# Expert h turned on VectorE through DRAM instead of on TensorE, and buffers for the last stage's own rows

### Which function is being tuned?

```python
x = x + tanh(g_xattn) * attention(layernorm(x), ctx)          # cross attention, wq wk wv wo
xn = layernorm(x)
shared = silu(xn @ W1s.T) * (xn @ W3s.T) @ W2s.T              # 704 wide
logits = xn @ Wg.T; topk_w, sel = top_k(softmax(logits), 4)   # 16 experts
h = silu(xn @ W1[e].T) * (xn @ W3[e].T)                       # 352 wide, for the 4 chosen experts
routed = sum over e of topk_w[e] * (h @ W2[e].T)
x = x + tanh(g_ffn) * (shared + routed)
```

### Which lines change?

h of an expert tile is stored to a DRAM buffer in four column groups of 96 (32 of each 128-column block), read back with each group on 32 partitions, and transposed in 32 x 32 blocks by VectorE; ScalarE and VectorE then split all of it from SBUF. W2's rows are put in the matching order beforehand. The down product is made three steps after the up product instead of two. In the last stage the own rows of the second half have four buffers of their own, and their loads are issued before the first stores. In the routing stage the first tile's transpose stands one step later, and `side_hot` is filled by four copies in another order.

```diff
@@ routing_phase @@
-            then(dve.tensor_copy(side_hot[:].rearrange(...), ...))
+            for g in range(QUAD):
+                then(dve.tensor_copy(side_hot[:, g, :].rearrange(...), ...))
...
-                16: (lambda: experts_first(dve), lambda: first_low(1)), 17: (lambda: first_low(2), lambda: first_low(3))}
+                16: (lambda: first_low(1), lambda: first_low(2)), 17: (lambda: experts_first(dve), lambda: first_low(3))}
@@ expert_phase @@
-    hf = [sb(f"hf{u}", [P, FF], F32) for u in range(2)]
+    hf = [sb(f"hf{u}", [P, QUAD * FT], F32) for u in range(2)]
+    hs, ht = sb("hs", [P, QUAD, FT], F32), sb("hT", [P, FC, P], F32)
+    h_d = mem["h"].rearrange("(u q p) c -> u q p c", u=2, p=P)
@@ sync @@
+        def turn_h(t, u):
+            sp.wait_ge(h_ready, t + 1)
+            sp.dma_start(h_d[u].rearrange("q p c -> p q c"), hf[u][:].rearrange("p (q c) -> p q c", c=FT)).then_inc(h_out, 16)
+            sp.wait_ge(h_out, (t + 1) * 16)
+            wait(sp, h_turned, t)
+            sp.dma_start(hs[:], h_d[u].rearrange("q (r b) c -> (q r) b c", b=QUAD)).then_inc(h_in, 16)
+
         def step(t, v):
+            turn_h(t, v % 2)
             sp.wait_ge(slice_split, t + 1)
@@ scalar @@
-        def turn_h(t, u):
+        def high_h(t, u):
             act.wait_ge(h_turned, t + 1)
-            act.activation(h[u][0][:, 0:2, :], ps_h[:, 0:2, :], ACT.Copy)
-            act.activation(h[u][0][0:FT, 2, :], ps_h[0:FT, 2, :], ACT.Copy).then_inc(h_hi, 1)
+            act.activation(h[u][0][:], ht[:], ACT.Copy).then_inc(h_hi, 1)
 
         def step(t, v):
             u = v % 2
+            if later_than(t, 2):
+                take(t - 3, (v - 3) % QUAD)
+            high(t + 1, 1 - u)
             if later_than(t, 1):
-                take(t - 2, (v - 2) % QUAD)
-            if later_than(t, 0):
-                turn_h(t - 1, 1 - u)
-            high(t + 1, 1 - u)
+                high_h(t - 2, u)
@@ vector @@
+        def turn_h(t):
+            dve.wait_ge(h_in, (t + 1) * 16)
+            wait(dve, h_split, t)
+            dve.transpose(ht[:].rearrange("p k (b r) -> p b k r", r=SIDE),
+                          hs[:].rearrange("p b (k c) -> p b k c", c=SIDE)).then_inc(h_turned, 1)
+
+        def low_h(t, u):
             dve.wait_ge(h_hi, t + 1)
-            dve.tensor_tensor(h[u][1][:, 0:2, :], ps_h[:, 0:2, :], h[u][0][:, 0:2, :], ALU.subtract)
-            dve.tensor_tensor(h[u][1][0:FT, 2, :], ps_h[0:FT, 2, :], h[u][0][0:FT, 2, :],
-                              ALU.subtract).then_inc(h_split, 1)
+            dve.tensor_tensor(h[u][1][:], ht[:], h[u][0][:], ALU.subtract).then_inc(h_split, 1)
...
             turn(dve, t + 1, (v + 1) % QUAD)
-            if isinstance(t, int) and t == 1:
-                turn_h(0, 0)
-                slice_low(0, 0)
-            elif later_than(t, 0):
+            if later_than(t, 1):
+                turn_h(t - 2)
+            if later_than(t, 0):
                 slice_low(t - 1, (v - 1) % QUAD)
-                turn_h(t - 1, 1 - u)
             low(dve, t + 1, 1 - u)
+            if later_than(t, 1):
+                low_h(t - 2, u)
@@ tensor @@
-        def turn_h(t, u):
-            pe.wait_ge(h_ready, t + 1)
-            wait(pe, h_split, t)
-            for j in range(FC):
-                rows = P if j < FC - 1 else FT
-                last = pe.transpose(ps_h[0:rows, j, :], hf[u][:, j * P:j * P + rows], keep["ident"][:])
-            last.then_inc(h_turned, 1)
...
-            if later_than(t, 1):
-                down(t - 2, u, bases[v - 2] if v >= 2 else place(t - 2))
+            if later_than(t, 2):
+                down(t - 3, 1 - u, bases[v - 3] if v >= 3 else place(t - 3))
             bases[v] = place(t)
-            if later_than(t, 1):
-                turn_h(t - 1, 1 - u)
...
         last = tiles(pe, step)
+        down(last * QUAD + (QUAD - 3), 1, place(last * QUAD + (QUAD - 3)))
         down(last * QUAD + (QUAD - 2), 0, place(last * QUAD + (QUAD - 2)))
-        turn_h(last * QUAD + (QUAD - 1), 1)
@@ combining_phase @@
+    next_own = [free[k // 2](f"total{2 * IT + k}", [P, D], F32) for k in range(IT)]
...
+    def rows(tile):
+        k, before = place(tile)
+        return next_own[k] if before and tile >= 2 * IT else total[k]
...
             k, before = place(tile)
-            if before:
-                sp.wait_ge(total_out[k], before * 16)
-            sp.dma_start(total[k][:], (x2_d if tile >= 2 * IT else base_d)[tile]).then_inc(total_in[k], 16)
+            if before and tile >= 2 * IT:
+                sp.wait_ge(total_in[k], 16)
+            elif before:
+                sp.wait_ge(other_out[k - IT], 16)
+            sp.dma_start(rows(tile)[:], (x2_d if tile >= 2 * IT else base_d)[tile]).then_inc(total_in[k], 16)
...
+        for tile in order[2 * IT:3 * IT]:
+            load(tile)
+
         for n in range(2):
             own, other = (2 + n) * IT, n * IT
             for k in (own, own + 1, other, own + 2, other + 1, own + 3, other + 2, other + 3):
                 store(k)
-                if n == 0:
+                if n == 0 and k in (other + 1, other + 2):
+                    load(k - 1 + IT)
+            if n == 0:
+                for k in (other + 2, other + 3):
                     load(k + IT)
```

More of the change, by code:

```diff
@@ L950, in __init__ @@
         self.own_at, self.other_at = self.rest_at, last_at
+        self.next_own_at = [w + 4 * SC * D for w in (self.first_hi, self.first_lo)]
 class Shared:
@@ L1395, in found_tokens @@
             then(dve.memset(later.sources[:], 0))
-            then(dve.tensor_copy(side_hot[:].rearrange("p g (a i) -> p g a i", i=SIDE), keep["ident"][:].rearrange(
-                "p (g i) -> p g i", i=SIDE).unsqueeze(2).broadcast_to([P, QUAD, P // SIDE, SIDE])))
+            for g in range(QUAD):
+                then(dve.tensor_copy(side_hot[:, g, :].rearrange("p (a j b) -> p a j b", a=P // SIDE, b=QUAD), keep["ident"][:].rearrange(
+                    "p (b g j) -> p g j b", b=QUAD, g=QUAD)[:, g, :, :].unsqueeze(1).broadcast_to([P, P // SIDE, SIDE // QUAD, QUAD])))
             then(dve.tensor_scalar(side_i[:], token_i[:, 0:1], SIDE.bit_length() - 1, None, ALU.logical_shift_right))
@@ L1516, in expert_phase @@
         ps_u = banks.enter_context(nc.psum_tensor("c_ps_u", [P, 2, 2, 512], F32))
-        banks.enter_context(nc.psum_tensor("c_ps_spare", [P, 512], F32))
-        ps_h = banks.enter_context(nc.psum_tensor("c_ps_h", [P, 4, P], F32))
+        banks.enter_context(nc.psum_tensor("c_ps_spare", [P, 2, 512], F32))
         ps_y = banks.enter_context(nc.psum_tensor("c_ps_y", [P, 2, D], F32))
@@ L1521, in expert_phase @@
     u_ready, gate_ready, h_ready = sem("u_ready"), sem("gate_ready"), sem("h_ready")
+    h_out, h_in = sem("h_out"), sem("h_in")
     h_turned, h_hi, h_split = sem("h_turned"), sem("h_hi"), sem("h_split")
@@ L1632, in scalar @@
         last = tiles(act, step)
+        high_h(last * QUAD + (QUAD - 2), 0)
+        take(last * QUAD + (QUAD - 3), QUAD - 3)
         take(last * QUAD + (QUAD - 2), QUAD - 2)
-        turn_h(last * QUAD + (QUAD - 1), 1)
+        high_h(last * QUAD + (QUAD - 1), 1)
         def last_take():
@@ L1686, in step @@
             dve.wait_ge(gate_ready, t + 1)
-            dve.tensor_tensor(hf[u][:], ps_u[:, u, 1, 0:FF], gate[u][:], ALU.mult).then_inc(h_ready, 1)
+            dve.tensor_tensor(hf[u][:, 0:FF], ps_u[:, u, 1, 0:FF], gate[u][:], ALU.mult).then_inc(h_ready, 1)
             if isinstance(t, int):
@@ L1691, in step @@
                     sh.low(dve, 0, t)
+        for u in range(2):
+            dve.memset(hf[u][:, FF:], 0.0)
         last = tiles(dve, step)
-        turn_h(last * QUAD + (QUAD - 1), 1)
+        turn_h(last * QUAD + (QUAD - 2))
+        low_h(last * QUAD + (QUAD - 2), 0)
         slice_low(last * QUAD + (QUAD - 1), QUAD - 1)
+        turn_h(last * QUAD + (QUAD - 1))
+        low_h(last * QUAD + (QUAD - 1), 1)
         return lambda: dve.wait_ge(y_ready, last * QUAD + QUAD)
@@ L1737, in step @@
             for k in range(2):
-                if k and isinstance(t, int) and t == 1:
-                    turn_h(0, 0)
                 products = tripled(pe, ps_u[:, u, k, 0:FF], [
@@ L1764, in combining_phase @@
     assert free[0].at <= later.behind_xs
+    free = [Sbuf(nc, at) for at in later.next_own_at]
+    next_own = [free[k // 2](f"total{2 * IT + k}", [P, D], F32) for k in range(IT)]
+    for place, at in zip(free, (later.second_hi, later.second_lo)):
+        assert place.at <= at
     parts_in = [[sem(f"parts{v}_in")] * TOPK for v in range(3)] + [[sem(f"part{q}_of_parts3_in") for q in range(TOPK)]]
-    total_in, total_out = ([sem(f"total{k}_{n}") for k in range(2 * IT)] for n in ("in", "out"))
+    total_in = [sem(f"total{k}_in") for k in range(2 * IT)]
+    own_out, other_out = sem("own_out"), [sem(f"total{IT + k}_out") for k in range(IT)]
     summed, base_up = sem("summed"), sem("base_up")
@@ L1798, in store @@
             k, _ = place(tile)
```

(23 more changed lines are left out.)

### What does the profiler show before the change?

The page is one execution under the profiler, slowest core; times in us unless marked ns, Lnnn a source line. Parts: engine busy times, 40 slices in busy tenths (PEclk is TensorE's granted clock), DMA queues, the critical chain, the costliest instruction groups (busy, mean ns, idle before and its releaser), DMA issues.

```text
span 1053.4 us, 18188 instructions
## 1 busy us (share of the span) xinstructions
PE 1025.9 (97%) x5211; PEld 885.6 (84%) x5212; DVE 627.2 (60%) x1120; ACT 399.1 (38%) x724; POOL 483.9 (46%) x546
## 2 busy tenths in 40 slices
PE   6999999999999999999999999999999999999987
PEld 4888887887887887787899999999999999998766
DVE  4354375458345557886756555565555655556868
ACT  4421132123113213251555455554555545553222
POOL 6520201202020063007887666666666666645773
PEclk9999999999999999999999999999999999999998
DMA  8152474459137529305675555555555555546796
GB/s 315 47 160 109 131 250 110 159 164 272 48 114 238 199 101 373 96 22 185 178 220 178 169 176 174 167 176 170 176 176 166 175 169 180 173 157 238 235 306 219
DMA packets 80254, 186.23 MB, mean 177 GB/s; under 512 B 11552, under 2 KB 32160, under 8 KB 76960
## 3 DMA queue, kind: packets, MB, share of 16 engines
q1 hardware_dynamic: 53184, 117.26, 34.9%
q0 software_dynamic: 16672, 49.70, 15.4%
q10 hardware_dynamic: 10368, 18.88, 5.0%
HBM read 149.10 MB, written 49.28 MB: 188 GB/s over the span
## 4 chain that ended last, share of the span: by engine, by line
PE 82%; DVE 10%; DMA 3%; issue 2%; POOL 1%; ACT 1%; DVEq 0%; SPq 0%; ACTq 0%
PE c_ps_u L89 25%; PE ps_products L89 23%; PE c_ps_y L89 14%; PE ps_scores L89 8%; PE b_ps_u L89 5%; DVE d_ps_t L1872 2%; PE c_ps_h L1719 2%; PE b_ps_y L1040 1%; PE ps_transposed L717 1%; DMA out<-total 1%; DMA xs<-xn_dram,slot_sources 1%; POOL parts L1826 1%; DMA parts<-y_dram,token_slots 1%; PE d_ps_u L89 1%; DMA total<-x_dram 1%
## 5 line engine op out<-in xcount | busy, mean ns | idle before, releaser
L1498 POOL DMA_INDIRECT xs<-xn_dram,column x288 | 286.4, 995 | 96.3 <-issue 94.6
L89 PE MATMUL c_ps_u<-expert_hi,xT_hi 128*128 x576 | 192.1, 334 | 0.0
L89 PE MATMUL c_ps_u<-expert_hi,xT_lo 128*128 x576 | 185.7, 322 | 0.0
L89 PE MATMUL c_ps_u<-expert_lo,xT_hi 128*128 x576 | 185.0, 321 | 0.0
L1671 DVE TENSOR_TENSOR expert_lo<-stage,expert_hi 128x1088 f32 x72 | 93.2, 1294 | 65.9 <-ACT expert_hi L1622 50.5
L89 PEld LDWEIGHTS c_ps_u<-expert_lo,xT_hi 128*128 128x128 f32 x576 | 109.1, 189 | 0.0
L89 PEld LDWEIGHTS c_ps_u<-expert_hi,xT_hi 128*128 128x128 f32 x576 | 108.2, 188 | 0.0
L89 PEld LDWEIGHTS c_ps_u<-expert_hi,xT_lo 128*128 128x128 f32 x576 | 108.0, 188 | 0.0
L1687 DVE TENSOR_TENSOR hf<-c_ps_u,gate 128x352 f32<-128x352 f32 x72 | 37.8, 525 | 109.8 <-ACT gate L1613 109.8
L1622 ACT ACTIVATE expert_hi<-stage 128x1088 f32 x72 | 80.3, 1115 | 22.6 <-issue 20.5
L89 PE MATMUL c_ps_y<-expert_hi,hT_hi 128*128 (+1 forms) x216 | 84.8, 393 | 1.2 <-DVE hT_lo L1665 1.2
(11 more groups left out here) (301 smaller groups left out, 2395.9 us busy)
## 6 DMA issues: line engine op xcount, KB each, us to landing
stage<-we SPq DMA_DIRECT2D x76, 544.0 KB, 3.7
y_dram<-y ACTq DMA_DIRECT2D x72, 256.0 KB, 2.1
xs<-xn_dram,column POOLq DMA_INDIRECT x288
ctxT_raw<-ctxT SPq DMA_DIRECT2D x4, 1024.0 KB, 6.5
ctx_raw<-ctx SPq DMA_DIRECT2D x4, 1024.0 KB, 4.8
r_t<-x SPq DMA_DIRECT2D x4, 1024.0 KB, 5.3
x_dram<-r_t SPq DMA_DIRECT2D x4, 1024.0 KB, 4.3
out<-total SPq DMA_DIRECT2D x16, 256.0 KB, 3.9
```

The source lines that it names most:

```text
L89: last = pe.matmul(out, a[i], b[j], start=(n == 0), stop=(n == 3 * len(pairs) - 1))
L1498: pool.indirect_dma_start(xs[:, g, :], None, rows, bass.IndirectOffsetOnAxis(ap=sources[:, g:g + 1], axis=0)).then_inc(sem, 16)
```

### How long did it take before?

| | |
|---|---|
| time, median of 3 (lowest, highest) | 1054.83 us (1053.63, 1057.22) |
| profiled execution: time, span | 1055.02 us, 1053.4 us |
| TensorE (PE) busy, whole span | 97% |
| VectorE (DVE), ScalarE (ACT), GpSimd (POOL) busy | 60%, 38%, 46% |
| 700 to 800 us: PE, DVE, ACT, POOL busy | 100.00, 58.48, 51.65, 65.40 us |
| 700 to 800 us: granted clock, DMA share, moved | 1.00, 0.56, 173 GB/s |
| 1010 to 1030 us: PE, DVE, POOL busy, clock | 15.49, 12.34, 15.12 us, 0.88 |
| longest wait of PE in the last stage (up product for h of the shared part) | 4.5 us |

### Did it help?

Change in run time: +3.9%.

The changed kernel is slower: 1097.37 us median of 9 runs (1091.66 to 1103.91) against 1056.38 us of 10 runs for the kernel before (1053.27 to 1059.80), ratio 1.0389 with a 95% interval of 1.0362 to 1.0417. The profiled execution has a span of 1097.8 us, 44.4 us more than before's 1053.4 us.

What follows compares the result with a forecast made beforehand. TensorE was taken to bound the expert stage at 6.29 us a tile and to stay the limit, narrowly. Transposes removed 24 us, minus 2 at the stage's end, plus 4 in the last stage: 26 us, so 1029 us, range 1022 to 1041.

Steps and rivals of the forecast that it cites:

- Taking the transposes off TensorE saves 0.33 us a tile: Expert stage: three transposes of h hold TensorE's chain 0.33 us a tile; removing them saves 72 x 0.33 = 24 us.
- the nearest floor: Expert stage: GpSimd's four gathers and its hold, about 5.5 us a tile; TensorE stays the limit, narrowly.
- the new transpose: Expert stage, VectorE: the added transpose of h takes about 0.53 us, on an engine 58% busy.
- The trip fits with some 2 us over: Expert stage: h's store and load fit before VectorE asks for h, about 6.9 us after the product.
- landings of 2 to 3 us each: Expert stage: h store and h load each land in 2 to 3 us, judged from the y store's 2.1 us.
- The strongest way to slower: Expert loop: h's small-piece store and load queue behind slices and gathers; 6.6 us a tile, 1075 us; slower 0.05.
- a tile's slack of about 10 us: Expert loop, way to slower: h's trip must exceed this slack for the loop to run at 6.6 us a tile.
- Ends of the stage: End of expert stage: last h makes its trip while TensorE has about 7 us of work; 1 to 2 us lost.
- The last stage: Last stage: own buffers remove TensorE's 4.5 us wait for first-half stores; 4 us counted as gain.
- the first tile: First tile's move behind a sum, like the split copy: worth under 1 us either way.

### Why was the prediction wrong?

I forecast 1029 us with a range of 1022 to 1041, and 0.92 for faster; measured were 1097.37 us against 1056.38.

**The main cause.** Each tile's h store is issued 0.5 us behind the 544 KB load of a weight slice, shares the DMA engines with it, and lands after 4.8 us (median) instead of at most 2.4; SyncE waits for that landing in the same list in which it issues everything else, and with 1.8 us (median) of its own the list takes 6.7 us from one h store to the next, where TensorE needs 5.95. Over 64 tiles this lost 30.9 us; the first seven tiles and the drain lost 21.9 more, and the stages around the expert stage won 8.4 back. With nothing changed but the slice issued right behind the store, the kernel took 1046.82 us, and SyncE could issue the load of h 2.44 us after the store. With the order as in the change and the slices' bytes left out (so that later tiles multiply stale weights) it took 1043.60 us, with 2.32 us. The swap also puts SyncE's work for the slice inside its wait for the store; that this is not the whole of it is shown by the kernel without the slices' bytes, which keeps the list as it was and still turns in 5.95 us.

**Taking the transposes off TensorE saves 0.33 us a tile: right.** I had summed TensorE's remaining work to 5.95 us a tile. With the slices' bytes out one tile followed the other in 5.95 us, 0.31 less than the 6.26 before; with the slice behind the store, all bytes moving, in 6.06. GpSimd, which I had put at 5.5 us a tile and called the nearest floor, did not bind in these two, nor did VectorE (0.58 us for the new transpose, 0.53 forecast).

**"The trip fits with some 2 us over": the step that failed.** I took landings of 2 to 3 us each for the h store and the h load from the store of y, at 2.1 us in the kernel before. But that store was issued 2 us before a slice, not just behind one, and ran with the engines 0.56 busy; in the changed kernel the y store itself took 4.1 us. A landing belongs to what is in flight with it. And I compared the trip only with the 6.9 us until VectorE wants h. The engine that carries it was not costed: SyncE's blocking wait, the second issue, and the register work and issue of the slice are a loop of their own, and its period of 6.7 us, not h's latency, bound the changed kernel. From the store's issue to VectorE's transpose it took 7.5 us there and 7.3 us in the kernel with the two issues swapped, which was 50 us faster: the slow landing beside the slice had only moved from the store, for which SyncE stops, to the load, for which it does not.

**The strongest way to slower, priced at 1075 us and given 0.05, came true in its size and in part of its causes.** It said small pieces, queueing behind slices and gathers, and 6.6 us a tile; measured were 6.75. Its own step, a trip longer than a tile's slack of about 10 us, is not what happened: SyncE's loop bound first. The pieces are worth 17 us (1080.33 us with runs of 1536 bytes). The queue as such is not the trouble: with slices on ScalarE's queue, at 1076.52 us, the store took as long (4.97 us), and what had gone was 1.2 us of SyncE's list. The chance was too low because the argument gave it no number: the page of before had a slice landing in 3.7 us in every tile, and the diff put the h store as the next thing on SyncE after the slice.

**Ends of the stage: mis-sized.** I put 1 to 2 us at the end and nothing at the start; the first seven tiles lost 13.0 us and the drain 8.9 in the changed kernel, and still 7.3 and 5.6 with the slice behind the store. At the start the traces show SyncE twice issuing 16 loads for the shared rows ahead of an h store: before the first one, for which h was ready at 496.6 us and which was issued at 500.67, and again between one slice and the next h store. The changed kernel's SyncE, then VectorE:

```profile
525.46 0.35 SPq L1570 DMA_DIRECT2D stage<-we  x1
525.85 8.49 SPq L999 DMA_DIRECT2D last_xs<-xn_dram  x16
535.11 0.38 SPq L1562 DMA_DIRECT2D h_dram<-hf  x1
539.30 0.34 SPq L1565 DMA_DIRECT2D hs<-h_dram  x1
```

```profile
541.78 0.58 DVE L1678 STREAM_TRANSPOSE hT<-hs 128x384 f32<-128x384 f32 x1 [7.92 <-DMA hs<-h_dram]
```

The h that VectorE had ready at 533.2 us was not stored before 535.11. Leaving out the slices' bytes helped there by 2 us only (55.6 us for the first seven periods against 57.6). How much of the loss at the start is due to these issues was not tried. The two ends are why even the better order, at 1046.82 us, beats the rest of the change without any round trip (1048.22 us) by 1.4 us only: its steady loop gains 13.8 us over 64 tiles, and the first seven tiles and the drain give 7.8 and 5.6 us back.

**The last stage: right; the first tile: under-sized.** I had 4 us for the own buffers and under 1 us for the first tile; alone, both together gave 7.7 us. Of the 6.3 us between the two profiled executions 3.9 lie behind the last down product and 1.8 ahead of the stage's first product. TensorE's wait of 4.5 us and the store and load in front of it are gone there too.

### What carries over to other kernels?

Before a round trip through DRAM is put into a loop, write down the issuing engine's whole list for one turn, with every wait at the landing it has beside the loop's other transfers, and compare that sum with the period that is hoped for; an engine with no arithmetic can bound the loop. A small transfer that somebody waits for goes ahead of the big one that nobody waits for: here two swapped issues were worth 50 us, and a second queue in place of the swap only 21. And cost the first and last turns by themselves, where other issues stand in the same list.

### What did the runs show of the hardware?

A second queue did not shield the store. Issued by SyncE 0.3 us behind a slice of ScalarE's queue, the h store took 4.97 us, against 4.80 us when issued 0.5 us behind a slice on SyncE's own queue. The Trainium skill says so in "DMA: Bandwidth & Descriptors", section "Issuing engines are not separate DMA queues": DMAs of the scalar, sync and gpsimd engines run on the same 16 DMA engines and interleave, and several issuers save only issue time. This case's runs agree on both halves, the landing kept and SyncE's list shorter by 1.2 us (0.44 us from the load's issue to the next store's, where h was ready, against 1.6). With the two issues swapped the load of h stood some 1.2 us behind the slice, and VectorE had it after 4.9 us instead of 2.5.

The Trainium skill gives, in "DMA: Bandwidth & Descriptors", section "Specifications", 512 bytes as the least size for full rate. The runs agree in direction: the pieces of 384 bytes cost 0.17 us of landing here against runs of 1536, and 17 us in all. The landing alone, 72 times, would be 12 us, an estimate; the y stores beside it landed after 4.1 us instead of 3.8. How the 17 us divide was not measured, and no run tried a size near 512.

Waits on TensorE could cost more than their length. In the changed kernel it stood idle for 4.48 us before 509.25 us and for 7.07 us before 545.11, and the granted clock was 0.83 from 500 to 520 us and from 540 to 560; from 510 to 515 it was 0.50, the lower level of 1.2 GHz. Nine down products took 4.20 us there and 2.09 us elsewhere, as in these pieces of the chain of the changed kernel:

```profile
509.25 4.20 PE c_ps_y L89 x9
...
545.11 4.21 PE c_ps_y L89 x9
```

A wait of 1.93 us before 525.93 did not bring the clock down: it was 1.00 from 520 to 540 us.

DMA share was no guide: the engines were 0.76 busy in the slow loop and 0.88 in the fast one.
